# One core: a message sum taken apart in two of eight chunks, an end worked through by halves, and a first batch in another order

**Profiler page.** The page is one execution under the profiler, slowest core; times in us unless marked ns, Lnnn a source line. Parts: engine busy times, 40 slices in busy tenths (PEclk is TensorE's granted clock), DMA queues, the critical chain, the costliest instruction groups (busy, mean ns, idle before and its releaser), DMA issues.

```text
span 435.5 us, 5085 instructions
## 1 busy us (share of the span) xinstructions
PE 413.8 (95%) x1662; PEld 296.6 (68%) x1662; DVE 288.0 (66%) x463; ACT 214.7 (49%) x263; POOL 213.8 (49%) x108
## 2 busy tenths in 40 slices
PE   7699889999999999999999999999999999999981
PEld 6567567776777767677767767777676777667560
DVE  6699855785468853788447844778547874462665
ACT  2555463545563375444745365543745356432261
POOL 1120844871378542882348723885438823461112
PEclk9699999999999999999999999999999999999995
DMA  7543162223612252213631245123623235230011
GB/s 243 222 147 106 57 223 76 70 98 120 217 51 96 96 176 116 96 48 104 233 96 48 96 144 193 48 96 96 219 70 96 62 117 159 96 98 0 2 50 48
DMA packets 21422, 48.23 MB, mean 111 GB/s; under 512 B 2080, under 2 KB 11040, under 8 KB 21280
## 3 DMA queue, kind: packets, MB, share of 16 engines
q1 hardware_dynamic: 21408, 48.05, 33.6%
HBM read 43.85 MB, written 4.19 MB: 110 GB/s over the span
## 4 chain that ended last, share of the span: by engine, by line
PE 85%; DVE 7%; issue 4%; POOL 2%; ACT 2%; DVEq 0%; POOLq 0%; ACTq 0%
PE ps_c L378 26%; PE ps_n L311 22%; PE ps_m L289 22%; PE ps_s L301 6%; PE ps_m L394 2%; PE ps_c L354 2%; PE ps_m L441 1%; DVE a_f L729 1%; PE ps_n L493 1%; PE ps_s L394 1%; PE ps_s L401 1%; ACT a_f L553 1%; POOL rstd L1105 1%; DVE gates L878 1%; DVE d_f L919 1%
## 5 line engine op out<-in xcount | busy, mean ns | idle before, releaser
L729 DVE TENSOR_TENSOR a_f<-a_f,adj_ring 128x1024 f32<-128x1024 f32 x64 | 115.8, 1811 | 110.5 <-ACT a_f L553 110.2
L311 PE MATMUL ps_n<-a_f,msg 128*128 128x512 f32 x256 | 120.2, 592 | 0.0
L553 ACT ACTIVATE a_f<-ps_s 128x1024 f32<-128x1024 f32 x64 | 65.5, 1024 | 110.4 <-PE ps_s L301 109.4
L1124 POOL TENSOR_TENSOR d_lo<-d_f,d_hi 128x1038 fp32r<-128x1038 f32 x21 | 62.7, 2985 | 59.4 <-ACT d_hi L572 59.4
L311 PEld LDWEIGHTS ps_n<-a_f,msg 128*128 128x128 f32 x256 | 48.2, 189 | 36.1 <-issue 30.7
L378 PE MATMUL ps_c<-d_lo,w_hi 128*128 128x512 f32 x161 | 64.5, 400 | 0.0
L378 PE MATMUL ps_c<-d_hi,w_hi 128*128 128x512 f32 x161 | 63.4, 394 | 0.7 <-DVE ab L935 0.7
L378 PE MATMUL ps_c<-d_hi,w_lo 128*128 128x512 f32 x161 | 63.8, 396 | 0.0
L301 PE MATMUL ps_s<-score_r,score_l 128*128 128x512 f32 x128 | 61.7, 563 | 0.8 <-ACT score_r L590 0.8
L1120 POOL TENSOR_TENSOR d_f<-h_f 128x1038 f32<-128x1038 f32 x21 | 57.7, 2750 | 8.6 <-ACT h_f L565 8.0
L301 PEld LDWEIGHTS ps_s<-score_r,score_l 128*128 128x128 f32 x128 | 24.3, 191 | 28.2 <-issue 25.6
(11 more groups left out here) (201 smaller groups left out, 677.2 us busy)
## 6 DMA issues: line engine op xcount, KB each, us to landing
adj_ring<-adjT_in SPq DMA_DIRECT2D x64, 512.0 KB, 3.3
x_f<-xT_in SPq DMA_DIRECT2D x8, 512.0 KB, 3.8
x_gate<-xT_in SPq DMA_DIRECT2D x8, 512.0 KB, 4.4
out<-gates SPq DMA_DIRECT2D x16, 256.0 KB, 2.6
gates<-w_c_in SPq DMA_DIRECT2D x1, 1088.0 KB, 5.9
gates<-w_ih_in SPq DMA_DIRECT2D x2, 192.0 KB, 7.1
gates<-w_hh_in SPq DMA_DIRECT2D x1, 192.0 KB, 7.3
w_node<-w_msg_in SPq DMA_DIRECT2D x1, 64.0 KB, 2.9
```

Source lines behind the costliest of these rows:

```text
L311: mm = pe.matmul(o, msg[p][:, c * P:(c + 1) * P], r, start=(c == 0), stop=(c == NC - 1))
L553: act.activation(a_f[c % ABUF][:], ps_s[:], ACT.Exp, scale=-1.0).then_inc(exp_done, 1)
L729: dve.tensor_tensor(a_f[c % ABUF][:], a_f[c % ABUF][:], adj_ring[:, c % SLOTS, :], ALU.mult).then_inc(masked, 1)
L1124: pool.tensor_tensor(d_lo[d][:], d_f[:], d_hi[d][:].bitcast(F32), ALU.subtract).then_inc(d_lo_set[d], 1)
```

**Timings so far.**

| what | before |
|---|---|
| median of three runs | 436.86 us |
| the profiled execution's own time | 437.27 us |
| span of its trace | 435.5 us |
| PE busy | 413.8 us (95%) |
| DVE busy | 288.0 us (66%) |
| ACT, POOL busy | 214.7, 213.8 us (49% each) |
| message sum, L311, PE, fp32, 256 records | 120.2 us, mean 592 ns |
| mask, L729, DVE, 64 times | 115.8 us, mean 1811 ns |
| exponential, L553, ACT, 64 times | 65.5 us, mean 1024 ns |
| chain that ended last: PE, DVE, issue, POOL, ACT | 85%, 7%, 4%, 2%, 2% |

**Task.**

```python
h = relu(bn1(conv1(xT)))                      # kernel size 1
x_conv = relu(bn2(conv2(h)) + xT).T           # 17 taps
s = x @ w_se.T + b_se                         # 3 numbers a node
A = exp(-(sq_i + sq_j - 2 * s @ s.T)) * adj   # 1024 x 1024
msg = relu(x @ w_msg.T + b_msg)
x_nmp = A @ msg
gi = concat(x_conv, x_nmp) @ w_ih.T + b_ih;  gh = x @ w_hh.T + b_hh
r = sigmoid(gi_r + gh_r);  z = sigmoid(gi_z + gh_z)
n = tanh(gi_n + r * gh_n)
out = layernorm(x + (1 - z) * n + z * x)
```

**Patch.** Three parts. (1) In all batches but the first, chunks 1 and 6 of the message sum are three fp32r matmuls of rounded and remaining parts, which ScalarE (`a_high`, `msg_high`) and VectorE (`a_low`, `msg_low`) make; the other six chunks stay fp32. (2) The normalization of the last batch but one moves into the last batch's slots 6 and 7, and the hidden-state product of the last batch's candidate gate into slot 4. Behind the loop the last sum chunk comes first, `n` is rounded by halves, and gates and blend go half by half with the tanh of the update gate after that of the candidate. The blend is written as z * (x - n) + (3x + n). The second half's transposes lie in two tensors, so that ScalarE and VectorE normalize a quarter each, and the store has three pieces. Ten matmuls that nothing reads stand between the two halves' transposes. (3) In the first batch the first difference is made on VectorE in place of GpSimd, ScalarE prepares the tap weights and the first difference ahead of the score operands, the rest of the messages follows the low parts, 14 and 16 transposes that nothing reads stand around the transposes of the score operands, and the convolution's matmuls are spread otherwise over the slots.

Constants and buffers:

```diff
+KEEP_WARM = 10
+SPLIT = (1, 6)
...
+        a_hi = sb("a_hi", [P, N], F32R)
+        a_lo = sb("a_lo", [P, N], F32R)
+        msg_hi = [sb(f"msg_hi{p}", [P, 2, P], F32R) for p in range(2)]
+        msg_lo = [sb(f"msg_lo{p}", [P, 2, P], F32R) for p in range(2)]
...
+        hn_last = h_f[:, 0:N]
+        def split_chunks(t):
+            return t.rearrange("p (c d) -> p c d", c=NC)[:, SPLIT[0]:SPLIT[1] + 1:SPLIT[1] - SPLIT[0], :]
...
+        def y_last(c):
+            return (ps_m if c < 3 * NC // 4 else ps_s)[:, c * P:(c + 1) * P]
```

TensorE:

```diff
+                if c in SPLIT and not first:
+                    k = SPLIT.index(c)
+                    pe.wait_ge(msg_lo_set, b)
+                    pe.wait_ge(a_lo_set, 2 * b + k - 1)
+                    for w, a in ((msg_hi[p], a_hi), (msg_lo[p], a_hi), (msg_hi[p], a_lo)):
+                        for o, r in zip(banks(ps_n), banks(a)):
+                            mm = pe.matmul(o, w[:, k, :], r, start=False, stop=False)
+                else:
+                    pe.wait_ge(masked, b * NC + c + 1)
+                    for o, r in zip(banks(ps_n), banks(a_f[c % ABUF])):
+                        mm = pe.matmul(o, msg[p][:, c * P:(c + 1) * P], r, start=(c == 0), stop=(c == NC - 1))
                 mm.then_inc(nmp_done, 1)
...
-            conv_until_first = (19, 26, 30, 33, 45, 57, len(conv_passes), len(conv_passes))
+            conv_until_first = (19, 26, 30, 33, 43, 52, 60, len(conv_passes))
...
+                    if c == 4 and last:
+                        pe.wait_ge(pre_n_set, b)
+                        three(banks(ps_m), W_HH + 2 * P, W_HH + 3 * P, banks(x_hi[p]), banks(x_lo[p]),
+                              True, True).then_inc(hn_ready, 1)
                     if c == 5 and not last:
                         pe.wait_ge(h_f_set, b + 2)
                         by_node(b + 1, 1 - p, b * NC + c + 1)
                     if c == 6 and not first:
-                        if not last:
+                        if last:
+                            pe.wait_ge(hn_act, b + 1)
+                        else:
                             pe.wait_ge(msg_f_set, b + 2)
                         turn_y(b - 1)
...
+            def keep_warm(n):
+                for _ in range(n):
+                    pe.transpose(ps_n[:, 0:P], ident[:], ident[:])
+            keep_warm(WARM_UP)
...
+            keep_warm(14)
             pe.wait_ge(ps_s_left, 1)
             score_operands(0)
+            keep_warm(16)
...
+            def turned(h):
+                pe.wait_ge(y_set, B + h)
+                for c in range(h * NC // 2, (h + 1) * NC // 2):
+                    mm = pe.transpose(y_last(c), g_n[:, c * P:(c + 1) * P], ident[:])
+                mm.then_inc(yT_ready, 1)
+            sum_messages(g, p, NC - 1, False)
             pe.wait_ge(exp_done, B * NC)
-            three(banks(ps_s), W_HH, W_HH + P, x_h, x_l, True, False)
-            sum_messages(g, p, NC - 1, False)
+            half_of(ps_s, W_HH, x_h, x_l, 0, True, False)
             pe.wait_ge(c_sum_set[0], B)
             pe.wait_ge(c_sum_set[1], B)
-            three(banks(ps_c), W_HH + P, W_HH + 2 * P, x_h, x_l, True, False)
-            pe.wait_ge(n_lo_set, B)
-            three(banks(ps_s), W_IHN, W_IHN + P, n_h, n_l, False, False)
-            three(banks(ps_c), W_IHN + P, W_IHN + 2 * P, n_h, n_l, False, False)
-            three(banks(ps_n), W_IHN + 2 * P, W_IHN + 3 * P, n_h, n_l, True, False)
+            half_of(ps_c, W_HH + P, x_h, x_l, 0, True, False)
+            pe.wait_ge(c_lo_set[1], B)
             pe.wait_ge(c_lo_set[0], B)
-            pe.wait_ge(c_lo_set[1], B)
+            half_of(ps_s, W_IHC, c_h, c_l, 0, False, False)
+            half_of(ps_c, W_IHC + P, c_h, c_l, 0, False, False)
             for h in range(2):
-                half_of(ps_s, W_IHC, c_h, c_l, h, False, True).then_inc(r_ready, 1)
+                if h == 1:
+                    half_of(ps_s, W_HH, x_h, x_l, 1, True, False)
+                    half_of(ps_s, W_IHC, c_h, c_l, 1, False, False)
+                pe.wait_ge(n_lo_set, B + h)
+                half_of(ps_s, W_IHN, n_h, n_l, h, False, True).then_inc(r_ready, 1)
+                half_of(ps_n, W_IHN + 2 * P, n_h, n_l, h, True, False)
+                half_of(ps_n, W_IHC + 2 * P, c_h, c_l, h, False, True).then_inc(in_ready, 1)
+                if h == 1:
+                    half_of(ps_c, W_HH + P, x_h, x_l, 1, True, False)
+                    half_of(ps_c, W_IHC + P, c_h, c_l, 1, False, False)
+                half_of(ps_c, W_IHN + P, n_h, n_l, h, False, True).then_inc(z_ready, 1)
+            for h in range(2):
                 pe.wait_ge(normed[h], B)
-                half_of(ps_m, W_HH + 2 * P, x_h, x_l, h, True, True).then_inc(hn_ready, 1)
-                half_of(ps_c, W_IHC + P, c_h, c_l, h, False, True).then_inc(z_ready, 1)
-                half_of(ps_n, W_IHC + 2 * P, c_h, c_l, h, False, True).then_inc(in_ready, 1)
-            for h in range(2):
-                pe.wait_ge(y_set, B + h)
-                for c in range(h * NC // 2, (h + 1) * NC // 2):
-                    mm = pe.transpose(ps_m[:, c * P:(c + 1) * P], g_n[:, c * P:(c + 1) * P], ident[:])
-                mm.then_inc(yT_ready, 1)
+            pe.wait_ge(r_act, B + 1)
+            turned(0)
+            pe.wait_ge(z_act, B)
+            for _ in range(KEEP_WARM):
+                pe.matmul(ps_c[:, 0:BANK // 2], w_hi[:, W_C1:W_C1 + P], x_hi[p][:, 0:BANK // 2], start=True, stop=True)
+            turned(1)
```

ScalarE:

```diff
+            def a_high(b, c):
+                if c == SPLIT[1]:
+                    act.wait_ge(nmp_done, b * NC + SPLIT[0] + 1)
+                else:
+                    act.wait_ge(nmp_done, (b - 1) * NC + SPLIT[1] + 1)
+                act.wait_ge(masked, b * NC + c + 1)
+                act.copy(a_hi[:], a_f[c % ABUF][:]).then_inc(a_hi_set, 1)
...
+                    if c == SPLIT[0] and not first:
+                        a_high(b, c)
...
+                    if c == 4 and last:
+                        act.wait_ge(hn_ready, b + 1)
+                        act.wait_ge(d_f_set[0], b + 1)
+                        act.activation(hn_last, ps_m[:], ACT.Identity, bias=dv[:, HB_N:HB_N + 1],
+                                       scale=0.5).then_inc(hn_act, 1)
...
+                    if c == SPLIT[1] and not first:
+                        a_high(b, c)
...
                         d_high(b + 1, 2, True)
-                    if c == 7 and not last:
+                    if c == 7:
                         if not first:
                             norm_apply(b - 1, 1)
                         c_high(b, 1, not first)
...
+            act.wait_ge(w_conv_in, 16)
+            act.activation(used(w_hi, 3, FULL), taps(2, FULL), ACT.Identity, scale=-1.0).then_inc(w_g2_hi_set, 1)
+            d_high(0, 0, False)
+            act.copy(used(w_hi, 0, GROUPS), taps(0, GROUPS)).then_inc(w_g0_hi_set, 1)
             act.wait_ge(score_zero, 2)
             act.wait_ge(aug_ready, 1)
             for h in range(2):
                 act.copy(score_l[0:KROWS, h * N // 2:(h + 1) * N // 2],
                          ps_s[2 * h * QUAD:2 * h * QUAD + KROWS, 0:N // 2]).then_inc(operands_set, 1)
-            act.wait_ge(w_conv_in, 16)
-            act.activation(used(w_hi, 3, FULL), taps(2, FULL), ACT.Identity, scale=-1.0).then_inc(w_g2_hi_set, 1)
-            d_high(0, 0, False)
-            act.copy(used(w_hi, 0, GROUPS), taps(0, GROUPS)).then_inc(w_g0_hi_set, 1)
-            msg_high(0, 0, False)
+            msg_high(0, 0, False, False)
             runs(act, batch)
-            n_high(B - 1, True)
-            c_high(B - 1, 1, True)
             c_high(B - 1, 0, True)
-            norm_apply(B - 2, 1)
+            act.wait_ge(nmp_done, B * NC)
+            act.wait_ge(in_ready, B - 1)
+            for h in range(2):
+                act.copy(n_hi[:, half[h]], ps_n[:, half[h]]).then_inc(n_hi_set, 1)
             for h in range(2):
                 act.wait_ge(r_ready, B + h)
                 act.activation(g_r[:, half[h]], ps_s[:, half[h]], ACT.Tanh, bias=dv[:, HB_R:HB_R + 1],
                                scale=0.5).then_inc(r_act, 1)
-                act.wait_ge(hn_ready, B + h)
-                act.activation(g_n[:, half[h]], ps_m[:, half[h]], ACT.Identity, bias=dv[:, HB_N:HB_N + 1],
-                               scale=0.5).then_inc(hn_act, 1)
+                act.wait_ge(pre_n_set, B + h)
+                act.activation(g_r[:, half[h]], g_r[:, half[h]], ACT.Tanh,
+                               bias=vecs[:, BI_N:BI_N + 1]).then_inc(n_act, 1)
                 act.wait_ge(z_ready, B + h)
                 act.activation(z_last[:, half[h]], ps_c[:, half[h]], ACT.Tanh, bias=dv[:, HB_Z:HB_Z + 1],
                                scale=0.5).then_inc(z_act, 1)
-                act.wait_ge(pre_n_set, B + h)
-                act.activation(g_r[:, half[h]], g_r[:, half[h]], ACT.Tanh,
```

(144 more changed lines are left out.)

**After the run.** Faster: a run takes 1.5% less time than it did.

The median of four runs is 429.93 us (429.60 to 430.92) beside 436.90 us for the kernel before: ratio 0.9848, 95% interval 0.9828 to 0.9867. The profiled execution took 429.81 us, its span is 428.0 us; before they were 437.27 and 435.5 us. So the kernel is 7.0 us faster (7.5 us by the spans), about half of the 13.9 us forecast, and outside the range.

What follows compares the result with a forecast made beforehand. TensorE was taken to set the pace mid-run, a chain of waits the end. Savings of 4.8 (split), 7 (end) and 2.5 us (start) sum to 14.3, giving 422.6 us; with 0.4 us for stalls, 423.0 us, range 419.0 to 428.5.

Steps and rivals of the forecast that it cites:

- the end: After the last sum matmul: a 25.9 us chain of waits without overlap, to become 7 us shorter net.
- the start: First batch: dummy transposes keep the clock up, differences come sooner from VectorE; its first mask moves up by some 2.5 us.
- the split: Message sum: two chunks in each of seven batches as six fp32r matmuls, 1.39 us against 1.73 us, saving 4.8 us.
- the forecast's way to a slower kernel: Steps added between mask and sum stick out by half, 1.4 us at each of 14 chunks: 442 us; slower 0.03.
- Taking the normalization of the batch before the last out of the end: Ahead of the last gate matmuls: 5.3 us of normalization goes into the last batch's loop.
- halving the rounding of n: After the last message sum: rounding n by halves should start the gates about 1 us sooner.
- The blend gains an operation a half and waits for the tanh: Last batch's blend: the added operation and the wait cost about 1.3 us back.
- Overlapping the first half's normalization with the blend: Last batch: the first half's normalization runs during the blend, saving about 2 us.
- The clock part: Start: eleven matmuls take 4.92 us at granted clock 0.66, 2.5 us at full clock; dummy transposes should keep it up.

**Why the prediction was wrong.**

The kernel became 7.0 us faster where 13.9 us were forecast. **The gain comes mainly from the split chunks of the message sum** (two of eight, three fp32r products in place of one in fp32): up to the complete sum of the last batch they bring 4.6 us, and with all chunks fp32 again the span was 431.2 us in place of 428.0. **The step that failed is the end**, forecast at 7 us and measured at 1.5 us (25.9 us before and 24.4 us after, from the last sum chunk to the end of the span; with the old end alone put back 25.9 us again). Of the 6.8 us between the forecast sum of 14.3 us and the 7.5 us between the spans, 5.5 us are the end, 1.1 us the start and 0.2 us the split.

- *The split saves 4.8 us, since TensorE sets the pace.* Right. Six batches became 0.64 us shorter each and the last 0.71 us, together 4.6 us, and TensorE was busy all 50.00 us of the stretch from 60 to 110 us before and after. The added roundings and subtractions stayed hidden in the loop: the forecast's way to a slower kernel, 1.4 us exposed at each split chunk, did not happen. It held up to the sum only. In the last batch another input, the convolution's gate operand, had become the later one, and 1.1 us of the split's gain did not reach the end: the end took 23.25 us with fp32 chunks and 24.36 us with split ones, as TensorE stood idle for that operand 0.34 and 1.44 us.
- *Taking the normalization of the batch before the last out of the end (5.3 us) and halving the rounding of n (1 us) start the blend 6.3 us sooner.* Wrong: 3.40 us (9.45 us from the sum to the first blend operation before, 6.05 us after). The prediction took the end for a chain of waits without overlap, but in the 5.33 us of that normalization TensorE was busy for 5.16 us with products of the same gates, by the busy times of before:

```profile
411.89:417.22 5.33, 5.16 (x21) 3.87 (x21) 3.89 (x13) 2.82 (x8) 3.19 (x3) 1.00 0.00 0
```

  So the reset gate's tanh started at 417.19 us for another reason than the normalization. With the 0.83 us that lie between this tanh and the first blend operation in after (408.88 to 409.71), the blend of before could have started at 418.02 in place of 419.05: an estimate of 1.0 us for what the normalization alone held up. The rest of the 3.40 us would be the work by halves; no run takes the two apart. Nor did the normalization leave the path: it went in front of the convolution's gate operands in the queues of ScalarE, VectorE and GpSimd, and the rounding of n stands behind those operands in ScalarE's queue, so it started 1.9 us after the sum and what its halving gave was lost there. The prediction did not ask which input of the gates would then come last. With the operands made ahead of that normalization, and the buffer between their halves no longer shared, the blend started 4.36 us after the sum; with the first half's reset gate products put ahead of the update gate's as well, and the first half's statistics taken later, 3.66 us after it.
- *The blend gains an operation a half and waits for the tanh, about 1.3 us.* The mechanism was right, its size wrong: the blend is 10.71 us against 7.45, 3.3 us more. VectorE waits 0.79 us in the first half for the candidate's tanh, which the old order filled with work on the update gate, and 0.93 us in the second, for transposes; 0.81 us are the first half's statistics, which before came after; the rest, 0.73 us, is what the added operation a half costs. With the statistics taken later the blend was 10.57 us, since the wait for the tanh is there either way. This is the path that sets the end: six gate matmuls fewer (1.4 us of TensorE) did not make it shorter, while a reset gate 0.7 us sooner made the end shorter by as much.
- *Overlapping the first half's normalization with the blend, about 2 us.* 1.4 us behind the blend (8.98 to 7.60 us), and 0.81 us of it is the statistics that now lie in the blend; the steps from the variance on still come behind it (from 420.42 us on).
- *The start, 2.5 us.* 1.4 us. The clock part was right: the eleven matmuls that took 4.92 us in a stretch with a granted clock of 0.66 take 2.81 us at 1.00. But the first exponential waits for ScalarE, which first makes the messages, and these wait for VectorE, which now makes the first difference too, by ScalarE's timeline of after:

```profile
17.29 1.06 ACT L641 ACTIVATE msg<-gates 128x1024 f32<-128x1024 f32 x1 [2.30 <-DVE gates L838]
...
18.37 1.02 ACT L603 ACTIVATE a_f<-ps_s 128x1024 f32<-128x1024 f32 x1
```

  TensorE's scores came 3.7 us sooner (19.65 to 15.97 us), the exponential 1.9 us (20.30 to 18.37 us), the first mask 1.9 us, the first complete sum 1.4 us. Of that, 0.4 us is nothing of the change: the 22 transposes ahead of everything took 4.32 us in this run and 4.71 us in that of before. No run puts the old start back, and with the new start the first sum came between 58.83 and 60.03 us, so the size of this part is the least certain.

The parts put together: 1.4 us at the start, 4.6 us of the split up to the sum and 1.5 us of the end are the 7.5 us between the spans.

**What to carry to other kernels.**

When work is moved out of a serial end into the loop before it, look up in each queue what it now stands in front of, and ask which input of the next stage comes last afterwards; 5.3 us taken off the chain and a halved rounding, 6.3 us in the forecast, brought 3.4 us, because TensorE's own queue ran beside that chain and the next input was close behind. A gain on the engine that sets the pace counts only as far as that engine's result is the last one to arrive: of 4.6 us of the split, 1.1 us was lost in the end. And a blend that hands a result to another engine and waits for its answer pays the round trip in each half, unless an operation that doesn't need the answer stands between.

**What the runs showed of the hardware that was not expected.**

- A small operation of GpSimd was stretched by a large one of VectorE on two SBUF inputs: 128x8 elements took 1.65 us alone and 2.55 us beside a 128x1024 subtraction that had started 0.17 us earlier, another 0.20 and 0.90 us beside a mask. The Trainium skill, page "SBUF — State Buffer", section "SBUF: two separate sides", says that the two engines share one pair of ports, held by one of them for a whole instruction. The trace agrees there: the 0.90 us operation ends with the mask, at 400.00 and 399.94 us. It went the other way in before, where a 128x8 product of VectorE took 1.26 us (0.17 us in after) and ended with GpSimd's subtraction, at 413.35 and 413.33 us:

```profile
411.99 1.34 POOL L1129 TENSOR_TENSOR c_lo<-c_f,c_hi 128x512 fp32r<-128x512 f32 x1 [18.81 <-ACT c_hi L602]
...
412.09 1.26 DVE L866 TENSOR_TENSOR norm_d<-norm_d 128x8 f32<-128x8 f32 x1
```

  But not every overlap cost time: in before the first of those GpSimd operations ran from 413.83 to 415.48 us, a 128x512 subtraction of VectorE from 414.83 to 415.52, and both took what they take alone, 1.65 and 0.69 us.
- The granted clock fell in the end where TensorE had stood idle. Without six gate matmuls it was idle for 3.64 us ahead of the last transposes, busy 0.05 us of the two from 417 to 419 us; the granted clock was 0.91 there and 0.50, the lower level (1.2 GHz), in the next two, by the busy times of that run:

```profile
417.00:419.00 2.00, 0.05 (x1) 0.05 (x1) 1.90 (x8) 0.00 (x0) 0.00 (x0) 0.91 0.00 0
419.00:421.00 2.00, 1.07 (x4) 0.67 (x4) 1.50 (x10) 0.00 (x0) 1.20 (x2) 0.50 0.00 0
```

  The last transposes took 0.69 and 0.63 us there, 0.44 and 0.38 us in the run of after, where it had stood idle for 2.40 us and the clock was 1.00 up to them; the end behind the blend was 0.4 us longer (8.03 against 7.60 us). Taking work from TensorE cost time.
- The same start code takes different times: the 22 transposes, which start at 1.57 or 1.58 us, took between 4.11 and 4.96 us in runs of the same beginning, and what follows moved with them (the first sum was rounded at 58.88 us in the first of these two and at 59.76 us in the other). A difference of half a microsecond between two spans says nothing as long as the first batch isn't taken out of it.
